# Head-spread keys by SBUF transfers, normalising on VectorE, and a head of few rows, in a three-layer sequence kernel

## The edit

- In six of the eight (layer, chunk) stages, ScalarE writes the keys once, scaled and with bias, to `k_all`, and SyncE's queue copies them with four SBUF to SBUF transfers, each of 32 rows of 1 KB, into `ks`; `ks` is no longer shared with the feed-forward activations and is zeroed once (GpSimd for layer 1's three). Wq and Wk have their columns reordered on the host so that the four heads of a block are interleaved.
- The layernorm application moves from ScalarE (scale and shift, with a GpSimd step for the shift) to VectorE (subtract and multiply in one instruction).
- In the head, the angles, the gate, the timesteps and the ada rows are kept on 4, 1 or 32 rows instead of 128; two small matmuls spread timesteps and rotation factors to 128 rows. The clock-keeping products are split 4, 2, 2, 1 instead of 9, 2.
- The 32 expert choices go to four column groups of TensorE instead of one, and are copied out in four pieces.
- All order lists are new; in PE's, steps of 32-row products stand between steps of 128-row products in other places than before.

```diff
-WARM_UP = (9, 2)
+K_LANDED = 16 * J
+WARM_UP = (4, 2, 2, 1)
+K_SENT = {(1, 1), (1, 2), (1, 3), (3, 0), (3, 1), (3, 2)}
...
 ORDER = { "PE": """
-        ada10 ada11 transposes_in10 keep_clock_a13 project_k10 project_q10 ada12 scores10 bv_out10
-        keep_clock_b13 transposes_in12 transposes_in11 keep_clock_c13 project_k12 project_k11 project_q11
-        choose_experts00 scores11 project_v10 project_q12 ada13 row_sums10 context10 attn_out10 project_v11
...
+        keep_clock_a13 keep_clock_b13 ada10 keep_clock_c13 ada12 transposes_in10 ada11 project_k10
+        project_q10 choose_experts00 transposes_in12 bv_out10 scores10 transposes_in11 project_k11 ada13
+        project_q11 project_v10 transposes_in13 project_k12 project_k13 scores11 row_sums10 context10
...
+    "SP": """
+        send_k11 send_k13 send_k12 send_k30 send_k31 send_k32 store32 store30 store31 store33""",
...
-    put("kspread", (p[:, None] % 32 // DH == np.arange(J)) * DH ** -0.5)
+    put("kspread", (p[:, None] % J == np.arange(J)) * DH ** -0.5)
...
-        act = [k[:, :, :, :].rearrange("p j b s -> p (j b s)").rearrange("p (c n) -> p c n", c=FC) for k in ks]
+        act = each("act", [P, FC, TOK])
+        k_all = each("k_all", [P, TOK])
...
+            def send_k(layer, c):
+                sp.wait_ge(q_copied[c], copied(layer, c, "k"))
+                if layer == 1:
+                    sp.wait_ge(pool_setup, 4 + (3, 1, 2).index(c) + 1)
+                for j in range(J):
+                    sp.dma_start(ks[c][j::J, j, :, :].rearrange("p b s -> p (b s)"), k_all[c][j::J, :])\
+                        .then_inc(k_spread[c], 16)
...
+            def copy_k(layer, c):
+                sca.wait_ge(projected[c], upto(layer, 1, 5))
+                sca.wait_ge(small_set, 1)
+                i = layer // 2
+                sca.activation(k_all[c][:, :], slot(c, 2), ACT.Identity, scale=DH ** -0.5,
+                               bias=k_bias[:, i:i + 1]).then_inc(q_copied[c], 1)
...
             pe.wait_ge(warm_set, 1)
             keep_clock(WARM_UP[0])
+            pe.wait_ge(pool_setup, 4)
+            pe.wait_ge(steps_made, 1)
+            pe.matmul(steps_ps, ones_row[:, :], steps_f[:, :], start=True, stop=True).then_inc(steps_made, 1)
+            keep_clock(WARM_UP[1])
+            pe.wait_ge(small_in, 16)
+            pe.wait_ge(rot_made, 3)
+            pe.matmul(rot_ps, small("to_tokens"), rot4[:, :, :].rearrange("p t c -> p (t c)"), start=True,
+                      stop=True).then_inc(rot_made, 1)
...
-                for o in range(A):
-                    pe.matmul(experts_ps[:, o * B:(o + 1) * B], expert_sb[:, o * A:(o + 1) * A],
-                              hot[:, 5, :], start=True, stop=True)
+                for at in range(A // G):
+                    for g in range(G):
+                        o = g * (A // G) + at
+                        pe.matmul(experts_ps[g * A:(g + 1) * A, at * B:(at + 1) * B], expert_sb[:, o * A:(o + 1) * A],
+                                  hot[:, 5, :], start=True, stop=True)
...
             def scores(layer, c):
                 pe.wait_ge(small_set, 1)
-                pe.wait_ge(k_spread[c], upto(layer, 1, 1))
-                pe.wait_ge(q_copied[c], upto(layer, 1, 1))
+                pe.wait_ge(k_spread[c], upto(layer, 1, 1) * K_LANDED)
+                pe.wait_ge(q_copied[c], copied(layer, c, "q"))
...
-            def norm_apply(which, c, src):
-                for t in range(TILES):
-                    sca.wait_ge(scale_made[c], SCALES[which] + 1 + t + 1)
-                    sca.activation(norm[c][:, t, :], src[c][:, t, :], ACT.Identity, scale=rstd[c][:, t:t + 1],
-                                   bias=shift[c][:, t:t + 1]).then_inc(normed[c], 1)
...
+            def norm_apply(which, c, src):
+                dve.wait_ge(scale_made[c], NORM[which] + 1)
+                for t in range(TILES):
+                    dve.tensor_scalar(norm[c][:, t, :], src[c][:, t, :], mv[c][:, t, 0:1], rstd[c][:, t:t + 1],
+                                      ALU.subtract, ALU.mult).then_inc(normed[c], 1)
```

More of the change, by code:

```diff
@@ new lines @@
+    "DVE": """
+        rotate_sines10 rotate10 ada_rows00 small_operands00 stats_in10 stats_in11 modulate10 stats_in12
+        one_hot_domains00 modulate12 spread_k10 modulate11 stats_in13 out_bias10 add_bias10 peaks10
+        modulate13 subtract_a10 transpose_probs10 add_bias11 normalise10 peaks11 subtract_a11 middle10
+        add_bias13 norm_mid10 peaks13 transpose_probs11 subtract_a13 add_bias12 peaks12 normalise11
+        transpose_probs13 subtract_a12 middle11 after_ffn10 transpose_probs12 normalise13 norm_mid11
+        middle13 norm_mid13 normalise12 out_bias30 adapter_bias20 middle12 norm_mid12 after_ffn11
+        after_ffn13 adapter_out20 adapter_norm20 stats_adapted30 adapter_bias21 adapter_bias23 norm_in30
+        adapter_out23 adapter_out21 adapter_norm23 after_ffn12 stats_adapted33 adapter_norm21
+        stats_adapted31 norm_in33 peaks30 adapter_bias22 norm_in31 subtract_a30 adapter_out22 spread_k33
+        subtract_b30 adapter_norm22 stats_adapted32 peaks33 norm_in32 subtract_a33 transpose_probs30
+        subtract_b33 peaks31 subtract_a31 subtract_b31 normalise30 transpose_probs33 middle30
+        transpose_probs31 peaks32 subtract_a32 subtract_b32 norm_mid30 normalise31 normalise33
+        transpose_probs32 middle31 middle33 norm_mid31 normalise32 norm_mid33 middle32 norm_mid32
+        after_ffn33 after_ffn31 after_ffn32 after_ffn30""",
@@ L146 @@
 SMALL = {}
-for _name, _width in [("angles", B // TB * ANGLES), ("gate", B // TB), ("quarter", ANGLES), ("freq", 1),
-                      ("cycles", 1), ("turns", 1), ("phase", 1)]:
+for _name, _width in [("angles", B // TB * ANGLES), ("gate", B // TB), ("quarter", ANGLES), ("to_tokens", P)]:
     _at = sum(w for _, w in SMALL.values())
@@ L151 @@
 NSMALL = sum(w for _, w in SMALL.values())
+WAVES = ["freq", "cycles", "turns", "phase"]
 def small_constants():
[L156 to L164, removed]
+    c = np.zeros((TB, NSMALL), np.float32)
+    for name, value in [("quarter", np.pi / 2 * (np.arange(ANGLES) < ANGLES - 2)),
+                        ("to_tokens", np.arange(TB)[:, None] == np.arange(P) // S)]:
         at, width = SMALL[name]
@@ L167, in small_constants, with wave_constants @@
     return c
+def wave_constants():
+    half = D // 2
+    p = np.arange(P)
+    freqs = np.exp(np.arange(half, dtype=np.float32) * np.float32(-np.log(10000.0) / (half - 1)))
+    freqs = np.concatenate([freqs, freqs])
+    return np.stack([freqs, freqs * np.float32(40.0 / (2 * np.pi)), np.where(p < half, 0.0, 0.25),
+                     np.where(p < half, 0.0, np.pi / 2)], axis=1).astype(np.float32)
 def group_in(quadrant, bank):
@@ L190, in shape_constants, with cond_seq @@
     return c
-def cond_seq(nc, x, fside, mask, cols, rows, consts, w_ada, w1, w3, experts, up_wT, smalls, steps,
+def cond_seq(nc, x, fside, mask, cols, rows, consts, w_ada, w1, w3, experts, up_wT, smalls, waves, steps,
              domains, out):
@@ L209, in cond_seq @@
         up_sb = sb("up_sb", [A, D])
-        small_sb = sb("small_sb", [P, NSMALL])
-        steps_sb = sb("steps_sb", [P, B], I32)
+        small_sb = sb("small_sb", [TB, NSMALL])
+        wave_sb = sb("wave_sb", [P, len(WAVES)])
+        ones_row = sb("ones_row", [1, P])
+        steps_f = sb("steps_f", [1, B])
+        steps_sb = sb("steps_sb", [1, B], I32)
         domain_sb = sb("domain_sb", [E + 1, B], I32)
@@ L228, in small, with wave @@
             return small_sb[:, at:at + width]
+        def wave(name):
+            at = WAVES.index(name)
+            return wave_sb[:, at:at + 1]
         ident = const("ident")
@@ L273, in cond_seq @@
         rstd = each("rstd", [P, TILES])
-        shift = each("shift", [P, TILES])
         feat = each("feat", [P, TOK])
@@ L342, in cond_seq, with copied @@
         STAT_STEPS = 2 * TILES
-        SCALES = {"in1": 0, "mid1": 1, "adapter": 2 + TILES, "in3": 3 + TILES, "mid3": 4 + 2 * TILES}
+        def copied(layer, c, what):
+            steps = [(at, name) for at in (1, 3) for name, sent in (("k", K_SENT), ("q", None), ("v", V_SENT))
+                     if sent is None or (at, c) in sent]
+            return steps.index((layer, what)) + 1
         def rows_of(tensor, c, b0=0, b1=HB):
@@ L385, in _ @@
             sp.dma_start(small_sb[:, :], smalls).then_inc(small_in, 16)
+            sp.dma_start(steps_sb[:, :], steps.unsqueeze(0)).then_inc(steps_in, 16)
             load_x(0)
@@ L388, in _ @@
             sp.dma_start(const_sb[:, :], consts).then_inc(consts_in, 16)
-            sp.dma_start(rows_sb[:, 0:2, :], rows[0:2, :].partition_broadcast(P)).then_inc(ada_rows_in, 16)
             load_x(1)
@@ L395, in _ @@
             load_x(2)
+            load_x(3)
             load_bias(0)
-            load_x(3)
+            sp.dma_start(expert_sb[0:E, :], experts).then_inc(expert_in, 16)
+            at = CONSTS["ident"][0]
```

(96 more changed lines are left out.)

178 lines of the change are left out of this document (87 added, 91 removed).

## The program it belongs to

```python
def L1(src, mask, timestep, bias):
    scale, shift = split(silu(sin_emb(timestep)) @ W_ada + b_ada)     # one row a sequence
    x = ln(src) * (1 + scale) + shift
    q, k, v = heads(x @ Wq + bq), heads(x @ Wk + bk), heads(x @ Wv + bv)   # 16 heads of 8
    probs = softmax(where(mask, -inf, q @ k.T / sqrt(8) + bias))
    x = x + (probs @ v) @ Wo + bo
    return x + gelu2((ln(x) * g2 + beta2) @ W1 + b1) @ W2 + b2        # W1: 128x512

def L2(x, domain):                    # adapter, 32 wide, expert 32x32 chosen by sequence
    h = gelu(x @ down_W.T + down_b)
    h = h @ expert_W[domain].T + expert_b[domain] + domain_emb[domain]
    return ln(h @ up_W.T + up_b + x) * ln_gamma + ln_beta

def L3(x, gate):                      # causal attention and ffn as in L1, layernorms with gains
    x2 = block(x)
    return x + gate * (x2 - x)
```

## The kernel as it stood

| | kernel before |
|---|---|
| time, median of 2 runs | 117.28 us |
| time of the profiled execution | 116.42 us |
| span of the profiled execution | 114.6 us |
| TensorE matmuls busy | 102.4 us (89%), 2161 instructions |
| TensorE weight loads busy | 76.7 us (67%) |
| VectorE busy | 82.3 us (72%), 230 instructions |
| ScalarE busy | 81.5 us (71%), 170 instructions |
| GpSimd busy | 58.7 us (51%), 104 instructions |
| chain that ended last | TensorE 46%, VectorE 24%, ScalarE 16%, issue 9%, DMA 3% |
| mean granted TensorE clock | 0.97 |

### One profiled run, no edit

One profiled execution on the slowest core, in us unless ns is written; L12 is line 12 of the kernel. 1 busy time (PEld: TensorE's weight loads), 2 busy tenths in 40 slices (PEclk: granted clock), 3 DMA queues, 4 the chain that ended last, 5 costly groups with the idle time before them and its releaser, 6 DMA issues.

```text
span 114.6 us, 5038 instructions
## 1 busy us (share of the span) xinstructions
PE 102.4 (89%) x2161; PEld 76.7 (67%) x2161; DVE 82.3 (72%) x230; ACT 81.5 (71%) x170; POOL 58.7 (51%) x104
## 2 busy tenths in 40 slices
PE   5859999999779999999999998779996998999990
PEld 2226676895558788467967794566674775789990
DVE  0695799999998994638713999999699997402122
ACT  4282122299697999989998654897986989799420
POOL 4049952694397348214494264602605045599940
PEclk9999999999999999999999999965799999999999
DMA  1679999100000000000000000000000000000122
GB/s 37 195 221 245 388 364 424 36 6 6 0 6 9 6 6 0 0 6 0 0 3 6 0 9 0 0 6 6 0 6 6 0 6 6 3 0 0 51 65 73
DMA packets 4040, 6.29 MB, mean 55 GB/s; under 512 B 898, under 2 KB 3106, under 8 KB 4018
## 3 DMA queue, kind: packets, MB, share of 16 engines
q1 hardware_dynamic: 3776, 5.88, 15.0%
q10 hardware_dynamic: 242, 0.09, 0.5%
HBM read 5.45 MB, written 0.52 MB: 52 GB/s over the span
## 4 chain that ended last, share of the span: by engine, by line
PE 46%; DVE 24%; ACT 16%; issue 9%; DMA 3%; DVEq 0%; ACTq 0%
PE ps L801 10%; PE ps L794 7%; ACT vs L594 5%; PE ps L649 4%; DVE peak L1004 4%; PE ps L732 3%; DVE ks L981 3%; PE ps L701 3%; DMA small_sb<-in_smalls 3%; PE ps L760 2%; PE ps L662 2%; PE ps L826 2%; PE ps L718 2%; DVE stats_all L913 2%; DVE pt L1024 2%
## 5 line engine op out<-in xcount | busy, mean ns | idle before, releaser
L425 POOL TENSOR_TENSOR rstd<-mv,half_pow 128x2 f32<-128x2 f32 x16 | 11.2, 701 | 23.1 <-DVE mv L916 23.1
L794 PE MATMUL ps<-feat,w_sb 128*128 128x256 f32 x64 | 17.1, 390 | 0.1
L801 PE MATMUL ps<-w_sb,ks 128*128 128x128 f32 x128 | 16.3, 279 | 0.0
L801 PEld LDWEIGHTS ps<-w_sb,ks 128*128 128x128 f32 x128 | 15.3, 192 | 0.8 <-issue 0.2
L622 ACT ACTIVATE ks<-ps,cols_sb 128x256 f32<-128x256 f32 x32 | 12.8, 490 | 2.0 <-PE ps L794 2.0
L794 PEld LDWEIGHTS ps<-feat,w_sb 128*128 128x128 f32 x64 | 11.0, 190 | 2.6 <-issue 1.0
L594 ACT COPY vs<-ps 32x256 f32<-32x256 f32 x32 | 11.5, 360 | 0.9 <-PE ps L732 0.3
L981 DVE SCALAR_TENSOR_TENSOR ks<-ps,cols_sb,const_sb 128x1024 f32<-128x1024 f32 x8 | 10.1, 1276 | 1.0 <-PE ps L718 0.9
L443 POOL TENSOR_TENSOR mid_b<-mid,rows_sb 128x256 f32<-128x256 f32 x8 | 5.8, 730 | 8.7 <-DVE mid L1037 8.7
L1024 DVE STREAM_TRANSPOSE pt<-sc 128x1024 f32<-128x1024 f32 x8 | 9.8, 1222 | 0.5 <-ACT sc L601 0.5
L1053 DVE SCALAR_TENSOR_TENSOR post<-ps,small_sb,mid_b 128x128 f32<-128x128 f32 x8 | 2.4, 346 | 10.4 <-PE ps L801 10.4
(11 more groups left out here) (123 smaller groups left out, 235.3 us busy)
## 6 DMA issues: line engine op xcount, KB each, us to landing
bias<-in_fside SPq DMA_DIRECT2D x4, 512.0 KB, 7.2
w_sb<-in_w SPq DMA_DIRECT2D x1, 832.0 KB, 10.2
w_sb<-in_w SPq DMA_DIRECT2D x1, 640.0 KB, 7.0
xin<-in_x SPq DMA_DIRECT2D x4, 128.0 KB, 3.5
out<-post SPq DMA_DIRECT2D x4, 128.0 KB, 1.8
rows_sb<-in_rows SPq DMA_DIRECT2D x1, 448.0 KB, 7.9
w_sb<-in_w SPq DMA_DIRECT2D x1, 192.0 KB, 4.1
wada_sb<-in_w_ada SPq DMA_DIRECT2D x1, 128.0 KB, 2.8
```

The source lines that it names most:

```text
L425: pool.tensor_tensor(rstd[c][:, :], mv[c][:, :, 1], half_pow[:, :], ALU.pow).then_inc(scale_made[c], 1)
L794: pe.matmul(slot(c, i), wf1[layer][:, i * P:(i + 1) * P], feat[c][:, :], start=True, stop=True).then_inc(ffn1_made[c], 1)
L801: last = pe.matmul(slot(c, 0)[:, t * D:(t + 1) * D], act[c][:, i, t * P:(t + 1) * P], wf2[layer][:, i, :], start=(i == 0), stop=(i == FC - 1))
```

## Expected

No single engine was taken to bound the kernel for long, TensorE being busiest. Terms: −2 ScalarE, −0.5 VectorE, −1 head, −1.5 mixed lists, +1 transfers = −4 us, giving 113.3 us, range 109.5 to 117.2.

## On the chip

New time over old: 1.0587, so slower.

| | before | after |
|---|---|---|
| time, median | 116.56 us (114.77 to 117.35, 10 runs) | 123.48 us (121.64 to 125.57, 11 runs) |
| ratio | | 1.0587, 95% interval 1.0503 to 1.0671 |
| profiled execution, span | 116.42, 114.6 us | 122.89, 121.1 us |
| TensorE matmuls busy | 102.4 us | 101.6 us |
| VectorE busy | 82.3 us | 87.5 us |

A forecast was written before the change was run, and what follows sets the result against it.

The forecast's parts named there:

- the transfers cost about 1 us, since other chunks fill the gap: Key spreads by transfer: four issues and a 1.8 us landing against 1.28 us on VectorE; +1 us where no chunk fills.
- strongest way to a slower time: Both layers: transfer spreads land over 3 us late, three chunks' scores wait, TensorE's clock falls; about 120 us, slower 0.13.
- the head comes out 1 us ahead: Head: one chunk's ada products ahead of the first transposes, −1.5 us, less 0.5 us for an extra matmul and copy.
- ScalarE's relief from 40 to 60 us is worth 2 us: From 40 to 60 us: of ScalarE's 7.7 us saving, mostly hidden behind TensorE, 2 us falls on the path.
- VectorE comes out 1.7 us ahead: VectorE loses 7.7 us of spreads, gains about 6 us of normalisations; 0.5 us counted, in the third layer.
- mixed lists save 1.5 us: TensorE's order by column group and mixed lists may save 1.5 us of narrow products.

## Review

### Why the prediction was wrong

**The main cause.** Spreading the keys by SBUF transfers brought two costs that together are most of the slowdown, and the savings of the change did not cover them. First, the way from k to the scores became a chain of copy, three issues and the last transfer's landing of 4.2 to 5.4 us where one VectorE instruction of 1.28 us had been: with the 24 transfers left out, the kernel took 119.49 us instead of 123.48, 1.0265 times the kernel before instead of 1.0587, which is 3.2 of the 5.9 points (a point is a hundredth of the time before). Second, the target must be zeroed, and GpSimd's clears held up small VectorE instructions in the head: with three clears put behind those instructions and nothing else changed, it took 119.71 us, 1.034 times, 2.5 points less. Two of the three clears are of the target; they were not held back without the third. With both changes it took 117.39 us, 1.0136 times, so 4.5 of 5.9 points are shown. The two overlap: once the other is gone, the transfers are worth 2.0 points and the clears 1.3.

These are prices against kernels in which nothing spreads the keys of those six stages. Against VectorE's spread it depended on the order lists. In the new lists the transfers were the cheaper way: with the three transferred chunks of the third layer put back on VectorE the kernel took 126.93 us. In the old lists they cost 24.9 us more than VectorE's spreads, with their copies and clears (147.03 us against 122.16).

**Step: the transfers cost about 1 us, since other chunks fill the gap.** This step failed. The landing itself was sized well (1.8 us forecast from the stores, 1.8 us median measured, 3.9 at most). The Trainium skill, DMA: Bandwidth & Descriptors, section Anatomy of one DMA — SWDGE (gpsimd) path, gives a fixed cost of about 2.0 us for a transfer issued from GpSimd; these were issued from SyncE, and the trace's 1.8 us is near it. But three issues, 1.78 us from the first to the fourth, and the copy of 0.48 us stand in a row with it, which makes 4.2 us at best. TensorE found no other work in three stages, where it stood 3.4 us, and the kernel lost about 3.8 us (the difference of the two ratios, 0.0322, of 116.56 us). The forecast's strongest way to a slower time, late landings in both layers with a fall of the clock behind them, was right in part, and slower had been given 0.13 in all: three waits and not six, and behind the two in the third layer the clock did not fall (granted clock 0.99 from 70 to 80 us, 1.00 from 80 to 100). The hold-up behind the clears is not in it.

**Step: the head comes out 1 us ahead.** This failed by more. The forecast read the line of 3.78 us as four products; it holds eight, those of both chunks. One chunk's four took 1.12 us in the kernel after, and yet the first projection of k began at 14.55 us, against 14.34 before, so nothing was won even ahead of the hold-up. Behind it, the first scores began at 20.34 us, not at 16.58 us or earlier. The forecast counted hops and products and had no term for what GpSimd would be doing while VectorE's small instructions ran; the new clears were put at nothing. With that hold-up gone the scores began at 18.39 us, still later than before. In the old lists the head alone brought no gain either (119.75 us, from 117.09 to 120.1), and its first projection took 1.06 us against 0.59, at the lower level of the clock by its durations; whether the fewer clock-keeping products ahead are the reason was not tried.

**Step: ScalarE's relief from 40 to 60 us is worth 2 us.** ScalarE's busy time there did fall, from 19.22 to 17.65 us. But TensorE was busy 19.65 of the 20 us before and 19.38 after: it stood for only 0.35 us there, so hardly more than that could be won. That could be read beforehand from the line that the forecast used, which had both numbers.

**Step: VectorE comes out 1.7 us ahead.** The normalisations took 397 ns each on average, not 250, so 8.6 us came for 7.7 us of spreading, and VectorE's busy time rose from 82.3 to 87.5 us with the held-up instructions of the head. The 250 ns had come from one instruction. Twenty of the 24 took 305 to 347 ns; the other four, 460 to 885 ns, ran beside GpSimd's 128x256 tensor_tensor instructions, and each ended within 0.1 us of the end of one. That the move in itself is bad is not shown: with the normalisations back on ScalarE in the new lists the kernel took 136.06 us.

**Step: mixed lists save 1.5 us.** Not seen. The experts' products took 0.7 us instead of 2.1, but TensorE stood 2.46 us ahead of them; its whole busy time fell by 0.8 us.

**What the steps come to.** Without the transfers' term the forecast had counted 5 us of savings. With the transfers and the hold-up both gone, and six spreads done by nobody, the kernel was still 1.4 points (1.6 us) slower than before: the savings that were to pay for the transfers did not come. That is 6.6 of the 10.9 us between the forecast (4 us less) and the measured time (6.9 us more); the two costs, 5.3 us against the 1 us forecast, are the rest.

**Open.** The remaining 1.4 points (normalisations, head, lists) were not taken apart; in the old lists the normalisations on VectorE cost some 2.4 us by the medians (122.16 us with them, 119.75 us, from 117.09 to 120.1, without). Nor is it shown why some landings took 2.8 to 3.9 us, but for the one whose own issue took 1.57 us. The clock's share was not run by itself. TensorE's stand of 2.46 us in the head was followed by products at the lower of its two levels, and with the clears held back the clock stayed at the upper one. But with the transfers left out as well, and no such stand, the mean from 20 to 30 us was 0.83; and in the changed kernel it was 0.83 from 60 to 70 us too, though TensorE was busy 10.00 of 10 us before that and 9.99 in it. So part of the prices above may be clock. Moving the experts behind the first scores gave 124.95 us; like putting the third layer's spreads back on VectorE it brought new waits, and neither price is that of the part it was meant to show.

### What to carry to other kernels

Price a transfer between two engines as the copy, plus the issues in a row ahead of the last, plus the landing, here 4.2 us at least against 1.3 us, and ask for each use what TensorE does meanwhile; saved engine time counts only where that engine, and not a full TensorE beside it, sets the pace. When a change gives GpSimd even idle-time work such as clears, look at which VectorE instructions run beside it: a single wait that kept them apart was worth 2.5 points of this kernel's time. A static order list is fitted to its parts, so a part put back alone measures the misfit too; leave a cost out, or hold back the engine that has time, to price it, and say against what the price is: a kernel with the work left out is not the kernel before.

### What the runs showed of the hardware that was not expected

- A 17x32 tensor_scalar on VectorE took 2.62 us behind three GpSimd clears of 0.95 us and got in only after the third, and a 17x32 cast took 1.50 us behind the last two in another run. Alone they take 0.23 and 0.14 to 0.16 us. GpSimd's clears followed each other with no gap in the records (15.23, 16.12 and 17.02 us, 0.95 us each).
- A VectorE instruction that reads PSUM was not held up: the 128x1024 spread of the keys, run beside the same clears in the kernel that held them back (16.81 us), took 1.27 us.
- Four normalisations of 128x128 (tensor_scalar in SBUF) that ran beside GpSimd's 128x256 tensor_tensor instructions took 0.46, 0.76, 0.74 and 0.89 us, where the other 20 took 0.31 to 0.35 us.
- Four transfers of 32 KB on one queue were issued 0.50 to 0.64 us apart, so that the last began 1.78 us after the first: three issues cost as much as the last transfer's 1.79 us from issue to landing.
- After 2.46 us without work TensorE ran the first scores in 1.95 us, at a mean granted clock of 0.86 from 16 to 20 us and 0.88 from 20 to 30 us; with the clears held back they took 1.13 us and the clock stayed at 1.00. The stand is not the only thing that goes with a lower clock: it fell to a mean of 0.83 from 60 to 70 us in the changed kernel, with TensorE busy 9.99 of 10 us.
